# Four early weight units loaded as two pairs of whole rows

**Profile.** One profiled execution on the slowest core, in us unless ns is written; L12 is line 12 of the kernel. 1 busy time (PEld: TensorE's weight loads), 2 busy tenths in 40 slices (PEclk: granted clock), 3 DMA queues, 4 the chain that ended last, 5 costly groups with the idle time before them and its releaser, 6 DMA issues.

```text
span 245.2 us, 3483 instructions; the slowest of 8 cores (240.2 to 245.2 us)
## 1 busy us (share of the span) xinstructions
PE 229.9 (94%) x1352; PEld 203.4 (83%) x1352; DVE 161.4 (66%) x253; ACT 128.9 (53%) x213; POOL 19.8 (8%) x34
## 2 busy tenths in 40 slices
PE   7179999999999999999999999999999999999980
PEld 6168889888888888988888988888988888888970
DVE  1346899579866677657888657866856565565223
ACT  3345665468755567545777547755744433333010
POOL 8220110004410100000200000000000000000000
PEclk9659999999999999999999999999999999999996
DMA  5999665535995565453596544544574445600005
GB/s 79 203 297 333 204 228 193 195 151 193 289 314 215 174 234 184 183 180 108 190 291 229 182 168 138 179 174 170 187 262 171 174 171 179 242 11 0 0 0 174
DMA packets 8768, 44.43 MB, mean 181 GB/s; under 512 B 1104, under 2 KB 2016, under 8 KB 4528
## 3 DMA queue, kind: packets, MB, share of 16 engines
q1 hardware_dynamic: 7632, 40.37, 48.8%
q0 software_dynamic: 1120, 3.84, 5.4%
HBM read 43.16 MB, written 1.05 MB: 180 GB/s over the span
## 4 chain that ended last, share of the span: by engine, by line
PE 86%; DMA 4%; SPq 4%; DVE 2%; ACT 1%; issue 0%; DVEq 0%
PE acc L776 82%; DMA raw<-in_weights 4%; PE proj L776 4%; SPq L265 2%; SPq L261 1%; DVE res L769 1%; DVE b_first L548 1%; ACT whi L342 0%; DVE wlo L539 0%; ACT rows_hi L342 0%; DVEq L111 0%; DVE r L631 0%; DVE r_uv L631 0%; DVE rows_sum L627 0%
## 5 line engine op out<-in xcount | busy, mean ns | idle before, releaser
L776 PE MATMUL acc<-x_both,whi 128*128 128x512 f32 (+1 forms) x424 | 147.5, 390 | 6.9 <-DVE x_both L539 6.9
L776 PE MATMUL acc<-x_both,wlo 128*128 128x256 f32 x408 | 115.3, 283 | 0.0
L539 DVE TENSOR_TENSOR wlo<-raw,whi 128x1024 fp32r<-128x1024 f32 (+2 forms) x76 | 88.7, 1167 | 29.3 <-ACT whi L342 29.3
L776 PEld LDWEIGHTS acc<-x_both,whi 128*128 128x128 f32 x424 | 79.6, 190 | 22.4 <-issue 7.7
L342 ACT ACTIVATE whi<-raw 128x1024 fp32r<-128x1024 f32 (+2 forms) x76 | 76.5, 1007 | 18.4 <-PE acc L776 13.4
L776 PEld LDWEIGHTS acc<-x_both,wlo 128*128 128x128 f32 x408 | 78.3, 192 | 1.3
L776 PE MATMUL acc<-act_both,whi 128*128 128x512 f32 (+1 forms) x189 | 59.6, 370 | 0.0
L776 PE MATMUL acc<-act_both,wlo 128*128 128x256 f32 x168 | 47.0, 280 | 0.0
L776 PEld LDWEIGHTS acc<-act_both,whi 128*128 128x128 f32 x189 | 34.1, 188 | 5.8
L776 PEld LDWEIGHTS acc<-act_both,wlo 128*128 128x128 f32 x168 | 31.7, 189 | 0.1
L342 ACT ACTIVATE x_both<-res 128x256 fp32r<-128x256 f32 (+2 forms) x20 | 9.2, 461 | 38.5 <-DVE res L654 16.7
(11 more groups left out here) (109 smaller groups left out, 137.4 us busy)
## 6 DMA issues: line engine op xcount, KB each, us to landing
raw<-in_weights SPq DMA_DIRECT2D x33, 1024.0 KB, 6.1
raw<-in_weights SPq DMA_DIRECT2D x4, 512.0 KB, 8.5
out_y<-res SPq DMA_DIRECT2D x3, 256.0 KB, 3.3
raw<-in_weights SPq DMA_DIRECT2D x4, 128.0 KB, 8.1
res<-in_x SPq DMA_DIRECT2D x2, 256.0 KB, 7.8
raw<-in_weights SPq DMA_DIRECT2D x2, 256.0 KB, 8.9
raw<-in_last_weights SPq DMA_DIRECT2D x1, 512.0 KB, 3.5
res<-in_x SPq DMA_DIRECT2D x1, 384.0 KB, 10.0
```

Of the source, the lines that this page charges most:

```text
L539: return nc.vector.tensor_tensor(dst, src, hi.bitcast(F32), ALU.subtract)
L776: return pe.matmul(dst, stationary, moving, start=start, stop=stop)
```

**Timings so far.**

| What | Value |
|---|---|
| three timed runs | 245.81, 248.24, 274.82 us (median 248.24) |
| the profiled execution's own time | 246.98 us |
| its span, slowest core | 245.2 us |
| spans of the eight cores | 240.2 to 245.2 us |
| TensorE busy | 229.9 us (94%) |
| VectorE busy | 161.4 us (66%) |
| ScalarE busy | 128.9 us (53%) |
| moved by DMA | 44.43 MB, mean 181 GB/s |
| packets under 8 KB | 4528 of 8768 |

**Task.**

```python
# per batch element: x is 256 tokens x 1024; the adapters (rank 16) are picked by id
x = x + (x @ W.T + b + 2.0 * (x @ A0[id0]) @ B0[id0])          # W 1024 x 1024
gate = x @ Wg.T + 0.5 * lora(x, id1)                           # Wg, Wu 2752 x 1024
up   = x @ Wu.T + 0.5 * lora(x, id1)
act  = silu(gate) * up
x = x + (act @ Wd.T + 0.5 * lora(act, id1))                    # Wd 1024 x 2752
x = x + 16.0 * (x @ B2[id2].T) @ A2[id2].T                     # two more adapters, one after the other
x = x + 16.0 * (x @ B3[id3].T) @ A3[id3].T
```

**Change tried.** Units 2 and 3 are loaded by one transfer of 1 MB, 8 KB on each partition, and so are units 4 and 5; before, each of the four was a transfer of 512 KB with 4 KB on each partition. ScalarE waits for the semaphore of the pair ahead of the rounding of its first unit. The loads of x, of unit 0 and of unit 1 are as they were, and so is the wait for the split x, which now stands ahead of the pair of units 4 and 5.

```diff
-EARLY = 3
+FROM_PAIR = 2
...
             for n, (u, a, b) in enumerate(W_PARTS):
+                if u >= FROM_PAIR:
+                    continue
                 c = slice(a * P, b * P)
                 sp.dma_start(raw_unit(u)[:, c], weights[u // 2][:, u % 2 * UNIT + a * P:u % 2 * UNIT + b * P]
                              ).then_inc(first_in[n], 16)
...
-            sp.wait_ge(x_split, len(X_PARTS))
-            for u in range(2 * EARLY - 2, 2 * EARLY):
-                sp.dma_start(raw_unit(u), weights[u // 2][:, u % 2 * UNIT:(u % 2 + 1) * UNIT]
-                             ).then_inc(first_in[len(W_PARTS) + u % 2], 16)
-            for q in range(EARLY, N_LOADS):
+            for q in range(FROM_PAIR // 2, N_LOADS):
                 s = q % RAWS
+                if q == FROM_PAIR // 2 + 1:
+                    sp.wait_ge(x_split, len(X_PARTS))
                 if q >= RAWS:
                     sp.wait_ge(split_done, split_count(2 * (q - RAWS) + 1))
...
-                if q < EARLY:
-                    act.wait_ge(first_in[len(W_PARTS) + u % 2], 16)
-                else:
-                    act.wait_ge(raw_in[s], 16 * (q // RAWS))
+                act.wait_ge(raw_in[s], 16 * (q // RAWS + (s > 0)))
...
-                act.wait_ge(first_in[n], 16)
+                if u < FROM_PAIR:
+                    act.wait_ge(first_in[n], 16)
+                else:
+                    act.wait_ge(raw_in[u // 2], 16)
                 rounded(whi[:, u, c], raw_unit(u)[:, c]).then_inc(hi_done, 1)
```

More of the change, by code:

```diff
@@ L179, in adapted_layers @@
         x_in = [sem(f"x_in{k}") for k in range(len(X_PARTS))]
-        first_in = [sem(f"first_in{n}") for n in range(len(W_PARTS) + 2)]
+        first_in = [sem(f"first_in{n}") for n in range(len(W_PARTS) - 2)]
         raw_in = [sem(f"raw_in{s}") for s in range(RAWS)]
```

**Predicted.** Loads were taken to set the pace at the start, then TensorE alone for 200 us; the profiled 246.98 us with 1.5 us for the later start gave 248.5 us, between 245.8 and 251.5.

**Outcome.** Change in run time: +2.1%.

The changed kernel takes 252.04 us (median of 4 runs, 250.68 to 252.53); the kernel before took 247.48 us beside it. The ratio is 1.021, with a 95% interval of 1.0173 to 1.0248. The change makes the kernel slower by about 2%, and whether it is just over or just under 2% is not decided. One run of the kernel before, of 274.82 us, was disturbed on the chip: it is not part of the ratios, but it stands among the four runs whose median is 247.48 us (246.71 us without it).

The account below looks back on a forecast made before the run.

Parts of the forecast that it names:

- the first half of the mechanism: At the start, unit 2 is usable only when all of the pair is in; its rounding starts at 21.0 us, not 18.2.
- the sum: About 2 us lost on the slowest core, taken as 1.5 us, added to the profiled 246.98 us: 248.5 us.
- The same bytes need the same time: Loads at the start: transfer engines full at 0.98 and 0.99 of their share, so cutting differently hardly changes the time.
- The 0.5 us that the longer rows were to bring: Loads of units 2 and 3: longer rows move a little faster, perhaps 0.5 us off the later rounding, an estimate.
- The idle time and its place: Ahead of the projection: TensorE idle 2.3 us, start about 23.2 us instead of 20.9; 0.24 us before bias rows given back.
- A second fall of the clock: New TensorE idle time drops the clock to 0.50: 6.8 us at half speed costs 3.4 us; slower by over 2%: 0.05.
- One core for all: Across cores: same order but own arrival times, so the slowest core's loss of about 2 us was taken as 1.5 us.
- Units 4 and 5: Their pair, loaded after units 2 and 3, is asked for early enough; the 200 us after it are TensorE's alone.

Follow-up runs that it names:

- the second comparison: The changed kernel run again without an edit, against the kernel before: 251.0 us against 246.73, ratio 1.0173 (1.0143 to 1.0204).

**Why the prediction was wrong.**

**What was predicted.** No difference over 2%: 248.5 us, between 245.8 and 251.5. The kernel takes 252.04 us, outside that range, with a ratio to before of 1.021 (1.0173 to 1.0248). The direction and the first half of the mechanism were right: the first of two joined weight units counts later, and TensorE waits for it. The step that failed is the sum. It put the fall of TensorE's clock behind that wait at nothing, as an unlikely way to a slower time, and the fall cost 2.75 us on the slowest core. It also took 1.5 us for the cores as a group where about 2 us had been worked out for the slowest one.

**The main cause.** Weight unit 2 counts as loaded only when unit 3 is in, too. TensorE then stands idle ahead of the projection whose factor is split behind unit 2, and on most cores (five of eight in each of two profiled executions) its clock falls from 1.00 to 0.50 of full speed, in that idle time or within the projection behind it. With the loads of before, 4 KB strips, and only the rounding of unit 2 made to wait for both strips, the kernel took 251.27 us against 247.56, ratio 1.015 (1.0096 to 1.0204): most or all of the loss, with none of the transfers changed. With only units 4 and 5 loaded as a pair it took 247.16 us, ratio 0.9986 (0.9966 to 1.0006): none of the loss.

**The same bytes need the same time: held.** It was argued that the transfer engines are full, so the cut of the bytes hardly moves their arrival. In the changed kernel the rounding of the pair began at 17.9 to 20.7 us, depending on the core; before, that of unit 3 began at 16.4 to 21.0 us. The 0.5 us that the longer rows were to bring can't be found: the middle of the eight cores was 19.6, 19.9, 20.5 and 21.2 us in four executions with the pair, and 19.8, 19.9 and 20.9 us in three with the strips. The Trainium skill says in "DMA: Bandwidth & Descriptors", section "Why a DMA increments its semaphore by 16 and not by 1", that only the full count of 16 means that all data have landed. The trace agrees as far as it shows it: ScalarE's two waits of 1.46 and 1.30 us on the slowest core before became one of 4.15 us on the slowest core after.

**The idle time and its place: held.** The projection (with the adapter factor, behind units 0 and 1) was to begin at 23.2 us after 2.3 us of idle time, and the 0.24 us that stood ahead of the bias rows (the matmuls with bias and adapter, behind unit 2) was to be given back. On the slowest core it began at 22.95 us after 2.95 us, 2.03 us later than on the slowest core before (20.92 us), and where the clock stayed up the way from it to the bias rows was 4.75 us, not 5.05: 0.30 us given back. That the projection hangs on unit 2 only by the order of the splits was shown by splitting its factor ahead of unit 2: it then started from 0.9 us ahead of the rounding of unit 2 to 0.5 us behind it, not 2.57 us behind it, and the kernel took 249.09 us against 247.56, ratio 1.0068 (1.0043 to 1.0093).

**The clock: the term that was missing.** A second fall of the clock was named as the strongest way to a slower time and priced at 3.4 us, near 252 us in all, but the likeliest case had none of it. It happened on five of eight cores of the profiled execution, the slowest among them. There the eight matmuls of the projection took 3.78 us, not 2.02, and from the projection to the bias rows it was 7.50 us, against 4.75 us on a core of the same execution that kept its clock: 2.75 us. Between the slowest cores of the two kernels the projection begins 2.03 us later and the way from it to the bias rows is 7.50 us long and not 5.05, which is 2.45 us: 4.48 us together. The medians are 4.56 us apart (252.04 less 247.48), in the second comparison 4.27 us (251.0 less 246.73). The two profiled executions are 5.55 us apart (252.53 less 246.98); the 1.1 us that the start does not explain lie in the last stores, which the change does not touch. That the measured time came so near the 252 us of this case is in part luck: its 3.4 us for the clock stand against 2.75 us, and its 1.5 us for the later start against 1.73 us (2.03 less 0.30 that is given back, as told above). That the idle time causes the fall was shown by filling it: with 30 matmuls on warm-up data ahead of the projection of the changed kernel, the projection took 2.03 to 2.13 us on all eight cores, where the same kernel without them, run beside it, had 2.53 to 3.78 us on five. The whole time was 249.92 us against 251.0; those intervals overlap, so what the clock alone costs in the end time is known by the stretches of the trace and not by that pair of medians. The Trainium skill, in "TensorE: Matmul & The Clock Gate", section "What's actually happening", names two clocks, 1.2 GHz idle or cold and 2.4 GHz busy; the trace agrees, with 0.50 and 1.00 in the stretches that hold no change.

**One core for all.** The 2 us of the slowest core were cut to 1.5 us since other cores have other arrival times. The time is that of the slowest core, so a spread of arrivals and of clocks adds to it. The eight cores reached the bias rows between 25.2 and 30.5 us after the change and between 22.0 and 26.0 us before.

**Units 4 and 5: held.** They were said to be asked for early enough. With only this pair joined, ScalarE came to unit 4 at 23.3 to 24.7 us and waited for it on none of the eight cores.

**What stays open.** Whether whole rows have a small effect of their own: the kernel with strips waited for together (1.0096 to 1.0204) and the changed one (1.0173 to 1.0248, and 1.0143 to 1.0204 the second time) can't be told apart. Open too is how much of the whole time the clock costs apart from the wait, since its 2.75 us are read from stretches of a trace and the fill took time itself.

**What to carry to other kernels.**

A transfer is one wait: when two pieces of work are joined into one transfer, the first becomes usable when the last one lands. With the transfer engines full (0.98 of their share here) the join brought nothing measurable in return. Join only loads that are in before anyone asks (units 4 and 5 here), and keep the piece that the engine at the limit needs next in a transfer of its own. Price new idle time of TensorE twice, as the wait (2.03 us later here) and as the slower stretch behind it (2.75 us), and on the slowest of the cores.

**What the runs showed that was not expected.**

The clock did not go by the length of the last wait. In the changed kernel's profiled execution a wait of 1.78 us ahead of the projection was followed by a projection of 3.43 us (core 0), and one of 3.07 us by 2.13 us (core 3). The fall can also come late: on core 6 of the second profiled execution of the changed kernel the projection began at 23.13 us after 3.66 us of idle time, and the granted clock was 1.00 until 24 us and 0.50 from 25 us on. What came before differs from core to core as well, in the waits for x and units 0 and 1. All that can be said is that of 24 cores with the projection behind unit 2's late rounding and no matmuls added, 18 had a slow projection (over 2.2 us), and that of 16 cores with the strips of units 2 and 3 counted one by one, none had; there the idle time ahead of the projection was at most 1.94 us.
